# Layer-0 attention in units of two heads, with a fused masked maximum, and a feed-forward clamp on GpSimd

### Which function is being tuned?

```python
x = x + L0_xattn(layernorm(x), ctx, ctx, mask, ...)
    scores = jnp.einsum('bhqd,bhkd->bhqk', q, k) / sqrt(16)
    scores = jnp.where(mask[:, None] == 0, -1e9, scores)
    out = jnp.einsum('bhqk,bhkd->bhqd', softmax(scores), v)   # then @ Wo + bo
x = x + L0_ffn(layernorm(x), ...)
    # bitlinear, twice, with a gelu between:
    xq = clip(round(x * (127 / x_scale)), -128, 127) * (x_scale / 127)   # x_scale: max |x| of a token
    y = einsum('bnd,hd->bnh', xq, ternary W) + b
```

### What does the change do?

A unit is two heads. One VectorE operation adds the mask to 256 scores of a row out of PSUM, writes the sum to SBUF and takes the row's maximum. The transposed probabilities and v are split into a high and a low part, and the product with v takes four single-pass matmuls (per head) instead of plain float32; v is padded with zeros so that four heads add up in one tile. The transposed probabilities of a unit fill two banks. Projections become jobs after given units, and loops over batches are written out. In the feed-forward GpSimd clamps after rounding and adds to X.

```diff
-            def row_max(b, h, first=False):
-                dve.tensor_tensor(sm[:, h % 4].rearrange("p t s -> p (t s)"), s_p[h % 2][:], lowered[:], ALU.add)\
-                   .then_inc(s_masked, 1)
-                dve.wait_ge(s_masked, b * H + h + 1)
-                dve.tensor_reduce(negmax[:, h % 4], sm[:, h % 4], AX.X, ALU.max, negate=True).then_inc(max_ready, 1)
+            def row_max(U):
+                dve.wait_ge(s_ps, U + 1)
+                if U >= 3:
+                    dve.wait_ge(exp_ready, 4 * (U - 2))
+                for a in range(2):
                     for t in range(TPB):
+                        at = slice(t * S, (t + 1) * S)
+                        ins = dve.tensor_tensor_reduce(sm[:, U % 3, a, t], s_p[U % 2][:, a, at], lowered[:, U // NU % 2, at], 1.0, NEVER,
+                                                       ALU.add, ALU.max, rowmax[:, U % 2, a, t:t + 1])
+                ins.then_inc(s_read, 1)
+                dve.wait_ge(s_read, U + 1)
+                dve.tensor_scalar(negmax[:, U % 4], rowmax[:, U % 2], -1.0, None, ALU.mult).then_inc(max_ready, 1)
+            def low_probsT(U):
+                dve.wait_ge(probsT_high, U + 1)
+                dve.tensor_tensor(probsT[:, U % 2, 1].rearrange("p a k s -> p (a k s)"), turned_p.rearrange("p a n -> p (a n)"),
+                                  probsT[:, U % 2, 0].rearrange("p a k s -> p (a k s)").bitcast(F32), ALU.subtract)\
+                   .then_inc(probsT_ready, 1)
...
+            act.wait_ge(w_loaded, LOADS)
...
-                product(pe, o_p[h // 8][r:r + PAD0, col:col + S], [v[:, c, h * PAD0:(h + 1) * PAD0] for c in range(TPB)],
-                        [probsT[:, h % 2, c] for c in range(TPB)]).then_inc(head_done, 1)
+            def turn(U):
+                pe.wait_ge(probs_ready, U + 1)
+                if U:
+                    pe.wait_ge(probsT_ready, U)
+                else:
+                    pe.wait_ge(job_ready, len(FIRST))
+                for a in range(2):
+                    for c in range(TPB):
+                        for t in range(TPB):
+                            at = c * S + t * P
+                            ins = pe.transpose(turned_p[:, a, at:at + P], probs[:, U % NB, a, t, c * P:(c + 1) * P], sh.ident[:])
+                ins.then_inc(probsT_ps, 1)
+            def values(U):
+                for a in range(2):
+                    for c in range(TPB):
+                        for hl in range(2):
+                            ins = pe.matmul(values_p[:, m % 2 * S:(m % 2 + 1) * S], v[:, b % 2, c, 2 * u + a], probsT[:, U % 2, hl, a, c],
+                                            start=(u % 2 == 0 and a + c + hl == 0), stop=(u % 2 == 1 and a + c + hl == 3))
...
+            for U in range(UNITS + 1):
+                if U < UNITS:
+                    turn(U)
+                if U:
+                    values(U - 1)
+                if U + 3 < UNITS:
+                    scores(U + 3)
+                if U in job_at:
+                    job(job_at[U])
...
+            def clamp(b, rounded, t, rounded_ready, ready):
+                pool.wait_ge(rounded_ready, b * TPB + t + 1)
+                pool.sem_inc(turn, 1)
+                pool.tensor_scalar(rounded[:, t], rounded[:, t], ROUND + QB, ROUND - QB - 1.0, ALU.min, ALU.max).then_inc(ready, 1)
...
-                    ins = dve.tensor_scalar(rounded[:, t], x[:, t], inv[:, t:t + 1], QB, ALU.mult, ALU.min)
-                ins.then_inc(steps, 1)
-                dve.wait_ge(steps, b * 5 + 5)
-                dve.tensor_scalar(rounded[:], rounded[:], -QB - 1.0, ROUND, ALU.max, ALU.add).then_inc(ready, 1)
+                    dve.tensor_scalar(rounded[:, t], x[:, t], inv[:, t:t + 1], ROUND, ALU.mult, ALU.add).then_inc(ready, 1)
```

More of the change, by code:

```diff
@@ new lines, in stage_l0_attention, with plan @@
+        SLOTS = {0: ("turn", 0), 1: ("out", 0), 2: ("v", 0), 3: ("kq", 0), 4: ("kq", 1), 6: ("kq", 2), 7: ("kq", 3)}
+        CONTEXT_AT, LOWER_AT, NORM_AT, BIAS_AT = 0, 3, 4, 2
+        jobs, job_at, job_of = [], {}, {}
+        def plan(kind, m, b, where, U=None):
+            job_of[kind, m, b] = len(jobs)
+            if U is not None:
+                job_at[U] = len(jobs)
+            jobs.append((kind, m, b, where, sum(1 for j in jobs if j[0] in ("turn", "kq")), sum(1 for j in jobs if j[0] == "kq")))
@@ new lines, in stage_l0_attention, with own, of_heads @@
+        for kind, m, where in FIRST:
+            plan(kind, m, 0, where)
+        for U in range(UNITS):
+            i, u = divmod(U, NU)
+            if u in SLOTS:
+                kind, m = SLOTS[u]
+                b = i - 1 if kind == "out" else i + 1
+                if 0 <= b < B:
+                    plan(kind, m, b, 7, U)
+        plan("out", 0, B - 1, 7)
+        def own(ap):
+            return ap.rearrange("p (h two e) -> p h two e", h=H, two=2)[:, :, 0]
+        def of_heads(t, b, low):
+            blocks = v[:, b % 2, t].rearrange("p (m r) (s e) -> p m r s e", r=4, e=DK0)
+            return [blocks[:, :, r, 2 * r + low] for r in range(4)]
@@ L253, in _, with split_v @@
-            layernorm_pool(pool, sh, stats_ready, rstd_ready, 0)
-            split_context(0)
[L255 to L258, removed]
+            def split_v(b):
+                pool.wait_ge(job_ready, 1 + job_of["v", 0, b])
+                for t in range(TPB):
+                    full = v_full[:, t].rearrange("p (m r e) -> p m r e", r=4, e=DK0)
+                    for r in range(4):
+                        ins = pool.tensor_copy(of_heads(t, b, 0)[r], full[:, :, r])
+                ins.then_inc(v_high, 1)
+                pool.wait_ge(v_high, b + 1)
+                for t in range(TPB):
+                    full = v_full[:, t].rearrange("p (m r e) -> p m r e", r=4, e=DK0)
+                    for r in range(4):
+                        ins = pool.tensor_tensor(of_heads(t, b, 1)[r], full[:, :, r], of_heads(t, b, 0)[r].bitcast(F32), ALU.subtract)
+                ins.then_inc(v_ready, 1)
@@ new lines, in _ @@
+            rstd(0)
+            split_context(0)
+            for b in range(2):
+                pool.memset(v[:, b].bitcast(F32), 0.0).then_inc(v_cleared, 1)
+            rstd(1)
+            pool.wait_ge(v_cleared, 2)
+            split_v(0)
+            normalize(0)
+            for U in range(UNITS):
+                i, u = divmod(U, NU)
+                if U + 1 < UNITS:
+                    normalize(U + 1)
+                if u == CONTEXT_AT and i + 1 < B:
+                    split_context(i + 1)
+                if u == BIAS_AT:
+                    add_bo(i)
+                if u - 1 in SLOTS and SLOTS[u - 1][0] == "v" and i + 1 < B:
+                    split_v(i + 1)
+                if u == NORM_AT and i + 2 < B:
+                    rstd(i + 2)
@@ L296, in invert_sums @@
[L296 to L317, removed]
-                    for t in range(TPB):
-                        keep_v(b + 1, t)
-                dve.wait_ge(out_ps, b + 1)
-                dve.tensor_tensor(xo[:], tiles(out_p[:]), over_tiles(bo[:]), ALU.add).then_inc(out_read, 1)
-                dve.wait_ge(out_read, b + 1)
-                dve.tensor_tensor(x_batch(sh, b), x_batch(sh, b), xo[:].rearrange("p t d -> p (t d)"), ALU.add).then_inc(x_done, 1)
@@ L333, in _ @@
-            for m in range(M0):
-                low_kq(0, m)
-            for t in range(TPB):
-                keep_v(0, t)
+                dve.tensor_tensor(w_split[:, 1], w[:], w_split[:, 0].bitcast(F32), ALU.subtract).then_inc(w_ready, 1)
+            low_job(0)
+            dve.wait_ge(w_high, 3)
+            for c in range(KD):
+                ins = dve.tensor_tensor(wv_split[:, 1, c].rearrange("p (h e) -> p h e", h=H), own(wv[:, c]),
+                                        wv_split[:, 0, c].rearrange("p (h e) -> p h e", h=H).bitcast(F32), ALU.subtract)
@@ L337, in _ @@
+            ins.then_inc(w_ready, 1)
             lower(0)
-            for h in range(3):
-                row_max(0, h, first=True)
-            invert_sums(0, 0)
+            for n in range(1, len(FIRST)):
+                low_job(n)
+                for U in SCORES_AFTER.get(n, []):
+                    row_max(U)
             dve.wait_ge(x_loaded, 16)
-            with dve.Fori(0, B - 1) as b:
-                batch(b, last=False)
-            batch(B - 1, last=True)
-            dve.wait_ge(x_done, B)
+            norm_statistics(1)
@@ new lines, in _ @@
+            norm_apply(1)
+            invert_sums(0)
+            for U in range(UNITS + 1):
+                i, u = divmod(U, NU)
+                if U + 1 < UNITS:
+                    invert_sums(U + 1)
+                if U - 1 in job_at:
+                    low_job(job_at[U - 1])
+                if U < UNITS:
+                    low_probsT(U)
+                if U % 4 == 0 and U:
+                    keep_att(U // 4 - 1)
+                if u == LOWER_AT and i + 1 < B:
+                    lower(i + 1)
```

(214 more changed lines are left out.)

263 lines of the change are left out of this document (111 added, 152 removed).

### Where does the old version spend its time?

The page is one execution under the profiler, slowest core; times in us unless marked ns, Lnnn a source line. Parts: engine busy times, 40 slices in busy tenths (PEclk is TensorE's granted clock), DMA queues, the critical chain, the costliest instruction groups (busy, mean ns, idle before and its releaser), DMA issues. The chain is left out here.

```text
span 2660.5 us, 38037 instructions
## 1 busy us (share of the span) xinstructions
PE 2199.5 (83%) x12724; PEld 1754.9 (66%) x12724; DVE 1520.6 (57%) x3093; ACT 1151.9 (43%) x2598; POOL 821.5 (31%) x564
## 2 busy tenths in 40 slices
PE   5999999354799998999969997958997898935991
PEld 4666566132677786777758786757997886834881
DVE  4565656586588887777755214573443454463552
ACT  3554556133577776677731452312332222210550
POOL 2332333001444544444420000036223440024404
PEclk8998889666899999999989998969998997965995
DMA  4000000101000000000015101013232121112423
GB/s 166 9 12 8 11 4 0 42 0 64 18 5 9 5 5 25 9 5 9 1 71 186 35 0 48 8 74 107 72 106 97 58 70 50 32 32 91 143 71 105
DMA packets 57754, 123.92 MB, mean 47 GB/s; under 512 B 10749, under 2 KB 36366, under 8 KB 54423
## 3 DMA queue, kind: packets, MB, share of 16 engines
q1 hardware_dynamic: 30454, 86.25, 9.4%
q10 hardware_dynamic: 21024, 19.15, 2.3%
q0 software_dynamic: 6144, 16.79, 2.0%
HBM read 96.46 MB, written 25.69 MB: 46 GB/s over the span
## 5 line engine op out<-in xcount | busy, mean ns | idle before, releaser
L850 POOL TENSOR_TENSOR c_probs<-c_probs,c_rsums 128x1024 f32<-128x1024 f32 x128 | 242.3, 1894 | 259.5 <-DVE c_rsums L936 259.5
L113 POOL TENSOR_TENSOR rstd<-var,minus_half 128x2 f32<-128x2 f32 (+2 forms) x46 | 40.3, 876 | 650.9 <-DVE var L101 650.9
L940 DVE TENSOR_TENSOR c_probsT<-bank,c_probsT 128x1024 fp32r<-128x1024 f32 x128 | 156.1, 1220 | 138.1 <-ACT c_probsT L1056 137.9
L240 POOL TENSOR_TENSOR a_probs<-a_probs,a_rsums 128x512 f32<-128x512 f32 x128 | 133.7, 1045 | 293.4 <-DVE a_rsums L298 293.4
L1051 ACT ACTIVATE c_probs<-bank,c_negmax 128x512 f32<-128x512 f32 x256 | 174.7, 686 | 44.9 <-DVE c_negmax L932 44.2
L1056 ACT ACTIVATE c_probsT<-bank 128x1024 fp32r<-128x1024 f32 x128 | 131.4, 1026 | 82.8 <-PE bank L1190 82.8
L932 DVE TENSOR_REDUCE c_negmax<-bank 128x2 f32<-128x1024 f32 x128 | 156.0, 1219 | 3.1 <-PE bank L1181 1.1
L365 ACT ACTIVATE a_probs<-a_sm,a_negmax 128x256 f32<-128x256 f32 x256 | 127.9, 504 | 61.0 <-DVE a_negmax L294 60.7
L1190 PE MATMUL bank<-ident,c_probs 128*128 128x128 f32 x1024 | 136.8, 277 | 15.3 <-POOL c_probs L850 8.1
L1205 PE MATMUL bank<-c_probsT,c_v 128*128 128x256 f32 x1024 | 141.0, 291 | 9.8 <-DVE c_probsT L940 3.9
L291 DVE TENSOR_TENSOR a_sm<-bank,a_lowered 128x512 f32<-128x512 f32 x128 | 87.2, 681 | 103.7 <-PE bank L433 101.4
(11 more groups left out here) (479 smaller groups left out, 6056.9 us busy)
## 6 DMA issues: line engine op xcount, KB each, us to landing
f_w_stage<-in_L_w SPq DMA_DIRECT2D x9, 2176.0 KB, 8.9
d_pieces<-in_L_tw SPq DMA_DIRECT2D x32, 512.0 KB, 4.4
h_w_stage<-in_L_w SPq DMA_DIRECT2D x8, 1024.0 KB, 5.4
x_sorted<-zero SPq DMA_DIRECT2D x1, 4992.0 KB, 23.8
y_sorted<-h_y ACTq DMA_DIRECT2D x39, 128.0 KB, 1.7
y_sorted<-f_y ACTq DMA_DIRECT2D x38, 128.0 KB, 1.7
h_xs<-x_sorted ACTq DMA_DIRECT2D x35, 128.0 KB, 2.1
f_xs<-x_sorted ACTq DMA_DIRECT2D x34, 128.0 KB, 2.0
```

Source lines behind the costliest of these rows:

```text
L240: pool.tensor_tensor(probs[:, h % 4], probs[:, h % 4], rsums[:, h % 4].unsqueeze(2).to_broadcast([P, TPB, S]), ALU.mult).then_inc(probs_re ...
L850: pool.tensor_tensor(probs[:, U % NB], probs[:, U % NB], rsums[:, U % 4].unsqueeze(2).to_broadcast([P, 2, SK]), ALU.mult)\
L940: dve.tensor_tensor(probsT[:, :, 1, U % TPB], turned_p, probsT[:, :, 0, U % TPB].bitcast(F32), ALU.subtract)\
```

### How long did it take before?

| what | us |
|---|---|
| time, median of 3 runs (2652.99 to 2659.5) | 2656.42 |
| the profiled execution, its time | 2662.28 |
| the profiled execution, its span | 2660.5 |
| layer-0 attention: weights awaited until | 15.93 |
| layer-0 attention: first scores start | 36.80 |
| layer-0 attention: last addition to X starts | 474.58 |
| 100 to 420 us: TensorE busy of 320.00 us, granted clock 0.92 | 300.72 |
| 100 to 420 us: VectorE, ScalarE, GpSimd busy | 185.89, 177.40, 111.27 |
| layer-0 feed-forward: two reductions for the maximum of h, one batch apart, start | 533.50, 549.33 |
| 515 to 620 us: VectorE busy of 105.00 us; TensorE | 93.36; 55.76 |

### Did it help?

The changed kernel takes 2531.32 us (median of 4 runs, 2527.54 to 2535.93); the kernel before took 2657.96 us beside it (4 runs, 2652.99 to 2665.09). The profiled execution has a span of 2525.8 us.

A forecast was written before the change was run, and what follows sets the result against it. TensorE was taken to bound layer-0 attention, VectorE the feed-forward. Heads at 370 instead of 438 us, less some 5 us at the start, gave attention 60 us less; feed-forward 8 us less: 2590 us, range 2550 to 2635.

The forecast's parts named there:

- Bound by TensorE: Layer-0 attention: TensorE sets the time, 2.23 us per head from scores to scores before the change.
- The product with v: Layer-0 attention: as split matmuls 0.12 us apart, eight cost a pair of heads 0.96 us instead of 1.96.
- 2.9 us for each of four blocks: Layer-0 attention: TensorE time of each block of projections, partly hidden behind the loop over turned probabilities.
- the forecast batch: Layer-0 attention: about 45 us, units with a projection ending by TensorE (about 6.2 us), the others by the loop.
- With scores and transposes unchanged: Layer-0 attention: scores and transposes keep their TensorE time, so a pair needs 3.5 us instead of 4.46.
- The loop over the turned probabilities: Layer-0 attention: filling both banks 1.25 us, ScalarE rounding 1.03, VectorE subtracting 1.22, then refilling; about 3.8 us with handovers.
- GpSimd stay below the others: Layer-0 attention: GpSimd, like ScalarE, stays below the engines and the loop that set the pace.
- The start loses some 5 us: Kernel start: some 5 us lost because every weight waits for wo behind the rest of x.
- The feed-forward: Layer-0 feed-forward: VectorE loses the clamp (1.23 us) and last addition; about 1.2 us less per batch, 8 us in all.
- that wait: Layer-0 feed-forward: VectorE waits for GpSimd's small clamp; no separate size given.
- The way to slower: Layer-0 attention: masked maximum takes 0.9 us per 256 elements, VectorE 5.5 us per pair, loop stalls; about 2670 us; slower 0.09.

### Why was the prediction wrong?

**The main cause.** Layer-0 attention was bound by TensorE, and the new units cut TensorE's time per pair of heads from 4.46 to 2.59 us: 0.83 us from the product with v, 0.65 from the scores, 0.39 from the transposes. A batch, which is eight pairs, fell from 54.99 to 37.22 us and TensorE's busy time in it from 50.77 to 33.03 us, with 4.2 us idle in both. Of the 17.8 us the pairs make 15.0. The projection of v, 256 columns wide instead of 512, makes 1.4 (1.53 us instead of 2.88), and the description of the change does not mention it. The 1.4 us left are about what the granted clock can give, 1.00 instead of 0.97 in these two batches (an estimate: 3% of 55 us). In the two profiled executions attention gained 118.5 us and the feed-forward 8.1.

**Bound by TensorE: right for the kernel before.** With the fused maximum put alone into the kernel before, VectorE had 4.5 us less to do per batch and the time stayed (ratio 1.0016, 0.9984 to 1.0047). In the changed kernel it is half right. With the product put back to plain float32 on 128 columns, TensorE's work per batch grew by 5.7 us, but the batch by 2.7 and the kernel by only some 13 us (2542.15 us), as TensorE's idle time fell from 4.2 to 1.15 us. That edit also takes work from VectorE and from GpSimd, and which of the two shortened the waits is open.

**The product with v: right in size.** 0.96 us per pair was forecast, 1.13 measured. The 0.17 us lie at the change from one kind of operation to the next: a projection's first two matmuls, too, start 0.22 us apart and its others 0.12. Yet the split is not what the gain needs: with plain float32 on 32 columns per head, as before, but two heads at a time, the kernel took 2519.57 us, no slower than the split.

**"2.9 us for each of four blocks" of projections: the step that failed first.** It is the term of the sum that was mis-sized. A block of keys and queries is twelve matmuls, 0.12 us apart, and it took 1.51 us from its first matmul to the next transposes. At 0.12 us, 2.9 us would be 24 matmuls; the forecast gives no row for the figure, and where it came from is not known. In the forecast a unit with such a block takes 6.2 us (3.5 and 2.9 make 6.4). With 1.5 us it needs 5.0, and four such units take the forecast batch from 45 to about 40 us. That is some 38 of the 59 us by which the forecast was off.

**"With scores and transposes unchanged": the step that failed second.** Scores were counted per head. But each head's queries and keys lie on their own 32 rows, and the matmuls of two heads that stand together in TensorE's stream run at the same time: in a stretch of 0.20 us after the first start there are two of them, where the kernel before had one. Eight took 0.67 us, as four did (0.66). With the scores of both heads made from the same rows, all else equal, they took 1.14 us. A batch then took 40.0 us where the changed kernel, at the same granted clock of 0.96, had 38.1; attention ended 20 us later, and the kernel took 2561.15 us. Issuing one head's four after the other's changed nothing that shows (2529.85 us), so it is the rows and not the alternation. The trace of the kernel before held the hint: its first two heads, whose scores stood together, show eight matmuls in 0.75 us, and the four of the third took 0.73.

```profile
36.80 0.75 PE L433 MATMUL bank<-a_kT,a_qT 32*128 32x256 f32 x8
38.72 0.73 PE L433 MATMUL bank<-a_kT,a_qT 32*128 32x256 f32 x4 [1.16 <-DVE a_sm L291]
```

The page "TensorE: Matmul & The Clock Gate" of the Trainium skill (Part 3: Packing small matmuls) says that matmuls of at most 32 rows placed at different multiples of 32 partitions run concurrently. The trace agrees, with 0.66 us for one head and 0.67 for two.

In the form with plain products on 32 columns, both halves of this show: with scores and products side by side the kernel took 2519.57 us (0.9488 of the kernel before), with neither 2576.17 us (0.9682), and scores and products went from 0.67 and 0.99 to 1.14 and 1.84 us per pair.

The slower of these two also shows how much of the gain needs neither the split nor two heads at a time: it is still 84 us faster than the kernel before. Its pair takes 3.95 us of TensorE (0.97, 1.84 and 1.14) instead of 4.46, the projection of v is narrow in it too, and TensorE is idle for 0.4 us of a batch instead of 4.2. How its gain divides among the parts of the new units was not tried.

The transposes fell from 1.18 to 0.79 us per pair. A part of it is what follows them: before a product of 32 columns eight took 0.97 us, before a plain product of 128 columns 0.87, before the split one 0.79. The page "TensorEngine Tiling (Array Packing)" of the Trainium skill (Key Properties) says that a change of tiling mode drains TensorE. The 0.10 us between the two plain forms are in line with it. How the rest divides is open.

**The loop over the turned probabilities: sizes right, its part in the pace too large.** TensorE fills both banks of turned probabilities, ScalarE rounds them and VectorE subtracts before they are filled again; 3.8 us were forecast for it, with the transposes at their old length, and it was to set the units without a projection. Its operations took 0.79, 1.03 and 1.22 us. Of TensorE's 4.2 us idle in a batch only 0.3 us end with VectorE's subtraction. 2.7 us end with GpSimd's normalized probabilities, though the forecast let GpSimd stay below the others, and 1.1 with the queries that VectorE makes.

**"The start loses some 5 us": too little.** Weights were there at 22.18 instead of 15.93 us, which is what the term meant. But the first transposes came at 54.42 instead of 43.26 us, 11 us later: TensorE stood idle for 9.97 us, because GpSimd splits v, after waiting for the statistics of the second batch, before it normalizes the first pair.

**The feed-forward: right, 8 us forecast and 8.1 measured.** VectorE's work per batch fell by 2.06 us, from 14.17 to 12.11, but the batch only by 1.21, from 15.83 to 14.62, as VectorE now waits 0.79 us for what follows GpSimd's small clamp; that wait was forecast. The large clamp, 2.48 us, ends within the time that VectorE spends on the next batch.

**The way to slower did not come.** The fused maximum took 0.42 us per 256 elements and started every 0.34 us, not 0.9.

A part that no term had: the granted clock. The stretch from first scores to the end of attention had 0.93 before and 0.95 after. In the batch shown of before it was 0.97, in the one after 1.00, the full 2.4 GHz. Between the two kinds of batches of the changed kernel, 37.22 us at 1.00 and 41.69 us at 0.88, lie 4.5 us. How much of the 127 us it makes is not settled, as no run held it fixed; 7% of the 439.64 us before, less 5% of the 326.46 after, would be some 15 us of the two profiled executions, an upper estimate.

### What carries over to other kernels?

Before costing small matmuls by their count, ask which rows and columns of the array each uses: with 32 rows or 32 columns per head, two heads in one run can cost what one does, and the order within the run matters little. Count the matmuls of every term from the trace, and note the row beside the figure: the largest error here was a term without one. A saving on an engine that waits for another was worth nothing, as the fused maximum showed. And work on the engine that sets the pace counts in full only while that engine never waits: 5.7 us more for TensorE per batch cost 2.7.

### What did the runs show of the hardware?

With one head's four score matmuls issued before the other's, on different 32 rows, the first two still started 0.01 us apart, and all eight took 0.68 us. Made from the same rows, the first two started 0.2 us apart, and the eight took 1.14 us. So the second head's first matmul did not wait for the first head's other three, which stood before it in the stream; the records do not name the head, and this is read from the times. The plain float32 products on 32 columns did the same: eight in 0.99 us, where four took 0.98, and 1.84 us on the same columns. And float32 split into a high and a low part on 128 columns (1.13 us per pair) was no faster than plain float32 with two heads side by side (0.99 us).
